# A state-space image tower on eight cores: the moving operands of three matmuls without their zero padding

## The chip, the cores and the metric

The kernel runs on the 8 NeuronCores of one Trainium2 chip. Each core takes 4 of the 32 images, 64 tokens in all, and every weight; nothing is exchanged between cores. The metric is the device time in microseconds of the slowest core.

## What is computed

The reference, cut to its core (float32 throughout; `_layernorm` is the usual one, with or without gain and bias):

```python
h = patches(x) @ W.T + b                      # 32 images, 16 tokens, 192 features
def mamba_layer(x):                           # d_inner 384, 16 states, rank 12
    xin, z = split(x @ inw.T, 2)
    xc = silu(conv4_causal(xin, convw) + convb)
    dt, Bs, Cs = split(xc @ xpw.T, [12, 28])
    dt = softplus(dt @ dtw.T + dtb)
    h_t = exp(dt * A) * h_{t-1} + dt * xc * Bs    # scan over the 16 tokens
    y = (sum_n h_t[n] * Cs[n] + xc * Dp) * silu(z)
    return y @ outw.T
r = h
for l in range(4):
    r = layernorm(mamba_layer(r), g[l], b[l]) + r
h = layernorm(h + r)
h = layernorm(h + moe(h))                     # 8 experts, top 2, 192 -> 768 -> 192, gelu
```

## The kernel before

Each engine has one hand-written list of instructions, and semaphores alone order the engines among each other. Activations lie transposed: features on the partitions, the core's 64 tokens (`NTOK`) along the free dimension. The 384 inner features are three chunks (`C`) of 128 partitions, the 192 model features two halves (`DK`, 96 partitions). All these matmuls are float32, which the chip does in two passes; each pass is a weight load and a matmul of its own in the trace.

Ahead of the layers, `tok` embeds the patches and transposes them into `xT`. A layer then runs on TensorE in this order (lines 497 to 521):

- `in_proj_conv` (L344) and `in_proj_gate` (L352): 6 chunks by 2 halves, each `in_half` (L341) with 128 columns of `inw_sb` as weights and `xT[:, l, k, :]` as moving operand. The first three chunks (xin) go to banks of their own; VectorE and ScalarE turn them into `xc` by the convolution (L745, L755, L608) and a SiLU (L615). The last three (z) go to `psZ`.
- `x_proj` (L360): `low` (L364) makes the 12 rows of dt's low rank from `xc[:, c, 0:NTOK]`; `b_tokens` (L390) makes B by tokens; `dt_proj` (L383) takes VectorE's copy `dtlow` (L760) as moving operand; `bc` (L368) makes B and C for the broadcasts, with `xc[:, c, :]` moving. VectorE copies that product (L764) and goes on with the softplus (L769 to L780), whose other half runs on ScalarE (L629 to L633).
- `keep_busy(5)`: five matmuls on zeros, whose results nobody reads. Other numbers of them stand ahead of `tok`, behind the last product of a layer and ahead of the router (`BUSY`, L77).
- broadcasts of B and C, transposes of u, outer products (`outer`, L410), the sum over states (`y_sum`, L443), `out_proj` (L453), the residual and the layer norm (L471, L478), from which VectorE writes the next layer's `xT` (L845).

Weights come in over SyncE's queue (L293 to L319), a layer ahead of their use in the first layers; x_proj of a layer waits for three of them (`ld_lay`, L501).

The moving operands `xT`, `xc` and `dtlow` are 128 columns wide (`PAD`), of which 64 are tokens. The other 64 of `xT` and `xc` are set to zero once, at the start (L848, L849); `dtlow` is set to one as a whole (L850), since its last row is the bias row. PE waits for the three memsets on `pads_set` (L338). `in_half`, `bc` and `dt_proj` move all 128 columns, and write 128 columns of PSUM; the readers take the first 64 of each (`z_in`, `dt_in`, L211 and L212).

Of the kernel before, what the change touches and what calls it, by code (L numbers as in the profile page):

```python
# [14 lines left out]
LAYERS = 4  # L15
# [3 lines left out]
RANK = 12  # L19
# [4 lines left out]
NTOK = BC * T  # L24
C = DI // 128
DK = D // 2
# [6 lines left out]
F = 768  # L33
FC = F // 128
HALF = F // 2
PAD = 128
CT = C * NTOK


# [43 lines left out]
def tower_program(nc, patches, tok_w, tok_b, in_w, xp_w, dt_w, out_w, lngb, gtok, smalls, a_log,  # L83
# [8 lines left out]
    with ctx:  # L92
        def sb(name, shape, dt=fp32):
            return ctx.enter_context(nc.sbuf_tensor(name, shape, dt))

        def pb(name, shape, dt=fp32):
            return ctx.enter_context(nc.psum_tensor(name, shape, dt))

        def sem(name):
            return ctx.enter_context(nc.semaphore(name))  # L100
# [19 lines left out]
        xpw_sb = sb("xpw_sb", [128, LAYERS, C, 128])  # L120

        dtw_sb = sb("dtw_sb", [RANK + 1, LAYERS, DI])
# [8 lines left out]
        eps_col = sb("eps_col", [128, 1])  # L131


        xT = sb("xT", [DK, LAYERS, 2, PAD])
        xTb = sb("xTb", [DK, 2, NTOK])
        acc = sb("acc", [128, C, NTOK])
        xc = sb("xc", [128, C, PAD])
        sz = sb("sz", [128, C, NTOK])
        xd = sb("xd", [128, C, NTOK])
        dtlow = sb("dtlow", [RANK + 1, PAD])  # L140
        BCf = sb("BCf", [128, NTOK])
        BCs = sb("BCs", [128, NTOK], bf16)
        rem = sb("rem", [128, NTOK])
# [58 lines left out]
        psX2, psZ = pb("psX2", [128, 512]), pb("psZ", [128, 512])  # L202

        psB = pb("psB", [128, 2, 512])

        psY, psO = pb("psY", [128, 512]), pb("psO", [128, 512])
        xin_bank = (psC[:, 0, :], psC[:, 1, :], psX2[:, :])
        tok_out = psO[0:NTOK, 0:D]

        nT = (psZ[0:DK, 0:NTOK], psX2[0:DK, 0:NTOK])  # L210
        z_in = psZ[:, 0:C * PAD].rearrange("p (c n) -> p c n", c=C)[:, :, 0:NTOK]  # L211
        dt_in = psX2[:, 0:C * PAD].rearrange("p (c n) -> p c n", c=C)[:, :, 0:NTOK]  # L212
        y_in = psY[:, 0:CT].rearrange("p (c n) -> p c n", c=C)
        bT_out = psO[0:NTOK, 0:NB_PE]
        uT_out = psO[0:NTOK, 0:C * 128].rearrange("p (c n) -> p c n", c=C)
# [31 lines left out]
        zeros_set, pads_set, misc_set, dA_zero = sem("zeros_set"), sem("pads_set"), sem("misc_set"), sem("dA_zero")  # L247
# [41 lines left out]
        with nc.Block() as block:  # L289
# [36 lines left out]
            def _(pe):  # L326
                def tok():

                    for half in range(2):
                        pe.wait_ge(ld_tok[half], (LDTOK, 16)[half])  # L330
                        for j in range(half * PC // 2, (half + 1) * PC // 2):
                            mm = pe.matmul(tok_out, pat_sb[:, j, :], tokw_sb[:, j, :], start=(j == 0), stop=(j == PC - 1))
                    mm.then_inc(tok_mm, 1)
                    pe.wait_ge(ld_eye, 16)
                    for k in range(2):
                        pe.wait_ge(xt0_done, k + 1)
                        pe.transpose(nT[k], xt0[:, k * DK:(k + 1) * DK], ident[0:NTOK, 0:NTOK]).then_inc(tokT_mm, 1)
                    pe.wait_ge(pads_set, 3)  # L338

                def in_half(l, dst, e, k):  # L340
                    return pe.matmul(dst, inw_sb[:, l % 2, k, e * 128:(e + 1) * 128], xT[:, l, k, :],  # L341
                                     start=(k == 0), stop=(k == 1))

                def in_proj_conv(l):  # L344

                    for c, k in IN_ORDER:
                        pe.wait_ge(xT_done, 2 * l + k + 1)
                        mm = in_half(l, xin_bank[c][:, 0:PAD], c, k)
                        if k == 1:
                            mm.then_inc(xin_mm, 1)  # L350

                def in_proj_gate(l):  # L352
                    if l == 0:
                        pe.wait_ge(ld_gate, 16)
                    for c in range(C):
                        for k in range(2):
                            mm = in_half(l, psZ[:, c * PAD:(c + 1) * PAD], C + c, k)
                    mm.then_inc(z_mm, 1)

                def x_proj(l):  # L360

                    def low(c):
                        pe.wait_ge(xc_done, C * l + c + 1)
                        return pe.matmul(psB[0:RANK, 0, 0:NTOK], xpw_sb[:, l, c, 0:RANK], xc[:, c, 0:NTOK],  # L364
                                         start=(c == 0), stop=(c == C - 1))

                    def bc(c):
                        return pe.matmul(psB[:, 1, 0:PAD], xpw_sb[:, l, c, :], xc[:, c, :],  # L368
                                         start=(c == 0), stop=(c == C - 1))

                    low(0)
                    low(1)
                    low(2).then_inc(dtlow_mm, 1)
                    b_tokens(l)
                    dt_proj(l)
                    bc(0)
                    bc(1)
                    bc(2).then_inc(bc_mm, 1)

                def dt_proj(l):  # L380
                    pe.wait_ge(dtlow_done, l + 1)
                    for c in range(C):
                        mm = pe.matmul(psX2[:, c * PAD:(c + 1) * PAD], dtw_sb[:, l, c * 128:(c + 1) * 128],  # L383
                                       dtlow[:, :], start=True, stop=True)
                    mm.then_inc(dt_mm, 1)

                def b_tokens(l):

                    for c in range(C):
                        mm = pe.matmul(bT_out, xc[:, c, 0:NTOK], xpw_sb[:, l, c, 2 * NST + NB_DVE:3 * NST],  # L390
                                       start=(c == 0), stop=(c == C - 1))
                    mm.then_inc(bT_mm, 1)
# [101 lines left out]
                pe.wait_ge(zeros_set, 1)  # L494
                keep_busy(BUSY["tok"])
                tok()
                for l in range(LAYERS):
                    pe.wait_ge(ld_in[l], 16)
                    in_proj_conv(l)
                    in_proj_gate(l)  # L500
                    pe.wait_ge(ld_lay[l], LDLAY)  # L501
                    keep_busy(BUSY["x_proj"])
                    x_proj(l)
                    keep_busy(BUSY["broadcasts"])
                    B_rows(l)
                    u_transposes(l)
                    C_rows(l)
                    y_skip(l)
                    for step, i in PE_ORDER:
                        if (step, i) == ("Y", Y_ORDER[1]):  # L510
                            if l < LAYERS - 1:
                                gain_rows(l)
                            else:
                                residual_transposes()
                        dict(P=outer, Y=y_sum)[step](l, i)
                    out_proj(l)
                    if l < LAYERS - 1:
                        residual_in(l)
                        keep_busy(BUSY["norm"])
                        norm_out(l)  # L520
                        keep_busy(BUSY["in_proj"])
# [4 lines left out]
                for k in range(2):  # L526
                    mm = pe.transpose(psO[0:DK, 256 + k * NTOK:256 + (k + 1) * NTOK], hpad[0:NTOK, k * DK:(k + 1) * DK],
                                      ident[0:NTOK, 0:NTOK])
# [6 lines left out]
                for k in range(2):  # L535
                    mm = pe.matmul(psO[:, 256:256 + E], hT[0:DK, k, :], wr_sb[:, k, :], start=(k == 0), stop=(k == 1))
# [199 lines left out]
            def _(dve):  # L736
# [108 lines left out]
                        dve.tensor_copy(xT[:, l + 1, k, 0:NTOK], nT[k]).then_inc(xT_done, 1)  # L845

                dve.memset(zeros[:, :], 0.0).then_inc(zeros_set, 1)  # L847
                dve.memset(xT[:, :, :, NTOK:PAD], 0.0).then_inc(pads_set, 1)  # L848
                dve.memset(xc[:, :, NTOK:PAD], 0.0).then_inc(pads_set, 1)  # L849
                dve.memset(dtlow[:, :], 1.0).then_inc(pads_set, 1)  # L850
                dve.memset(dA[:, :], 0.0).then_inc(dA_zero, 1)
                dve.memset(eps_col[:, :], EPS).then_inc(misc_set, 1)
# [238 lines left out]
```

## Time and profile before

| | |
|---|---|
| median of 3 runs | 144.17 us (143.56 to 144.76) |
| the profiled execution | 143.41 us |
| its span, slowest core (core 5) | 141.6 us |
| the cores' spans | 138.6 to 141.6 us |
| mean granted TensorE clock, by core | 0.931 (core 1) to 0.988 (core 7); core 5: 0.966 |
| busy, share of the span, core 5 | PE 87%, weight loads 62%, DVE 57%, ACT 47%, POOL 38% |
| the chain that ended last, by engine | PE 65%, DVE 12%, DMA 10%, ACT 8%, issue 2% |

Engines are PE (TensorE's matmuls), PEld (its weight loads, which overlap the matmuls), DVE (VectorE), ACT (ScalarE), POOL (GpSimd) and SP (SyncE, which issues most DMAs). Times are microseconds from the span's start, unless marked ns. The granted clock is the share of its full speed that TensorE was given; it has two levels, 1.2 and 2.4 GHz, which read 0.5 and 1.0. In the page's row of it, each digit is one of 40 equal slices, in tenths, 9 standing for 0.9 and more. The chain of waits is followed back from the last instruction: at each step to what released it, or to the instruction before it on its engine.

### The profile page before, as it was taken

The page shows a single profiled execution, that of the slowest core. Times are in us where ns is not written, and L with a number is a line of the kernel's source. Part 1 is how long each engine was busy: PE and PEld are TensorE (multiplying, and loading weights), DVE is VectorE, ACT ScalarE, POOL GpSimd, SP SyncE. Part 2 cuts the span into 40 slices and gives each one's busy share as a digit, 9 for nine tenths or more (in the row PEclk, how much of TensorE's full clock was granted, in tenths as well). Part 3 has the DMA queues.
Part 4 walks back from the last instruction along what each step waited for, and adds up shares of the span by engine and source line. Part 5 has one row for each costly group of instructions (what it writes and reads, how often), then busy time and mean ns, then how long its engine had stood idle before and what let it go on. Part 6 is the DMA issues. An engine that isn't in the chain of part 4 may idle for free.

```text
span 141.6 us, 2510 instructions; the slowest of 8 cores (138.6 to 141.6 us)
## 1 busy us (share of the span) xinstructions
PE 123.0 (87%) x869; PEld 88.5 (62%) x869; DVE 81.2 (57%) x212; ACT 66.8 (47%) x199; POOL 54.1 (38%) x82
## 2 busy tenths in 40 slices
PE   7688298899899599899779989968999999999970
PEld 2257194788587389768568967747884444656640
DVE  5515007996463899546499934469975473212131
ACT  0304723981347688056498506749811174225201
POOL 0001127994015999111699802369950000000000
PEclk9999757999999999999999999999999999999996
DMA  3855996000007689999999999000000000000000
GB/s 87 228 138 114 223 264 166 5 2 2 0 0 192 151 244 281 269 234 223 238 237 225 241 238 229 18 2 5 0 0 0 0 5 0 0 0 0 5 0 14
DMA packets 5748, 15.15 MB, mean 107 GB/s; under 512 B 1412, under 2 KB 2880, under 8 KB 5736
## 3 DMA queue, kind: packets, MB, share of 16 engines
q1 hardware_dynamic: 4936, 14.61, 42.5%
q10 hardware_dynamic: 800, 0.38, 1.4%
q8 instruction: 7, 0.11, 0.4%
q14 instruction: 5, 0.04, 0.1%
HBM read 14.94 MB, written 0.05 MB: 106 GB/s over the span
## 4 chain that ended last, share of the span: by engine, by line
PE 65%; DVE 12%; DMA 10%; ACT 8%; issue 2%; SPq 1%; DVEq 0%
PE psY L443 16%; PE psY L569 6%; DMA inw_sb<-in_in_w_dram 6%; ACT dA L642 4%; PE psX L410 4%; DMA outw_sb<-in_out_w_dram 4%; PE psB L548 4%; PE psC L548 4%; PE psY L492 4%; PE psO L453 3%; PE psB L368 3%; PE psX L383 3%; PE psB L410 3%; DVE acc L755 2%; PE psC L341 2%; PE psB L364 2%
## 5 line engine op out<-in xcount | busy, mean ns | idle before, releaser
L443 PE MATMUL psY<-hs,ident 128*128 128x192 f32 x128 | 23.9, 337 | 0.0
L996 POOL TENSOR_TENSOR hs<-hs,Cb 128x384 f32<-128x384 f32 x24 | 23.3, 993 | 0.0
L443 PEld LDWEIGHTS psY<-hs,ident 128*128 128x128 f32 x128 | 20.3, 189 | 2.1 <-DVE hs L809 0.7
L642 ACT ACTIVATE dA<-dt,na_sb 128x60 f32<-128x60 f32 x72 | 17.9, 333 | 7.9 <-DVE dt L780 7.9
L492 PE MATMUL psY<-zeros 128*128 128x512 bf16 x66 | 19.2, 428 | 1.0 <-DVE zeros L847 1.0
L987 POOL TENSOR_TENSOR dtA<-dt,na_sb 128x384 f32<-128x384 f32 x20 | 16.4, 843 | 0.3
L671 ACT ACTIVATE lnv<-mv,eps_col 64x1 f32<-64x1 f32 x6 | 1.8, 297 | 26.9 <-DVE mv L822 26.9
L492 PEld LDWEIGHTS psY<-zeros 128*128 128x128 bf16 x66 | 6.8, 109 | 8.4 <-issue 3.0
L800 DVE TENSOR_TENSOR_SCAN hs<-dA,psZ 128x384 f32<-128x384 f32 x12 | 11.3, 943 | 0.4
L800 DVE TENSOR_TENSOR_SCAN hs<-dA,psX 128x384 f32<-128x384 f32 x12 | 11.2, 937 | 0.0
L648 ACT ACTIVATE dA<-dtA 128x360 f32<-128x360 f32 x20 | 9.5, 497 | 2.5 <-POOL dtA L987 2.3
L569 PE MATMUL psY<-wo_sb,hs 128*64 128x192 f32 x96 | 9.0, 330 | 0.0
L1005 POOL TENSOR_TENSOR xTb<-xT,lngb_sb 96x128 f32<-96x128 f32 x4 | 1.6, 394 | 18.0 <-DVE xT L845 17.4
L569 PEld LDWEIGHTS psY<-wo_sb,hs 128*64 128x64 f32 x96 | 6.5, 136 | 2.1 <-issue 1.4
L800 DVE TENSOR_TENSOR_SCAN hs<-dA,psB 128x384 f32<-128x384 f32 x8 | 7.5, 941 | 0.1
L933 DVE TENSOR_SCALAR dtA<-dA,gateP 128x384 f32<-128x384 f32 x8 | 3.4, 420 | 7.1 <-ACT dA L712 7.1
L410 PE MATMUL psX<-Bd,uT 64*128 64x128 f32 x48 | 7.0, 280 | 0.0
L410 PEld LDWEIGHTS psX<-Bd,uT 64*128 64x128 f32 x48 | 5.9, 187 | 0.9 <-issue 0.9
L1013 POOL TENSOR_TENSOR xd<-xc,sm_sb 128x192 f32<-128x192 f32 x4 | 2.0, 511 | 11.6 <-ACT xc L615 11.6
L940 DVE COPY hs<-psZ 128x384 f32<-128x384 f32 x4 | 2.2, 556 | 7.0 <-PE psZ L560 7.0
L341 PE MATMUL psZ<-xT,inw_sb 96*128 96x128 f32 x48 | 6.0, 275 | 0.0
L453 PE MATMUL psO<-outw_sb,yg 128*64 128x192 f32 x24 | 4.7, 331 | 1.5 <-DVE yg L817 1.5
(151 smaller groups left out, 220.6 us busy)
## 6 DMA issues: line engine op xcount, KB each, us to landing
wi_sb<-in_wi_dram SPq DMA_DIRECT2D x8, 576.0 KB, 18.7
wo_sb<-in_wo_dram SPq DMA_DIRECT2D x8, 576.0 KB, 21.3
inw_sb<-in_in_w_dram SPq DMA_DIRECT2D x3, 576.0 KB, 7.4
outw_sb<-in_out_w_dram SPq DMA_DIRECT2D x4, 288.0 KB
xpw_sb<-in_xp_w_dram SPq DMA_DIRECT2D x4, 192.0 KB
tokw_sb<-in_tok_w_dram SPq DMA_DIRECT2D x2, 288.0 KB, 6.4
inw_sb<-in_in_w_dram SPq DMA_DIRECT2D x2, 288.0 KB, 8.0
pat_sb<-in_patches_dram ACTq DMA_DIRECT2D x1, 192.0 KB, 3.9
```

The costliest lines, as they stand in the source:

```text
L341: return pe.matmul(dst, inw_sb[:, l % 2, k, e * 128:(e + 1) * 128], xT[:, l, k, :], start=(k == 0), stop=(k == 1))
L410: mm = pe.matmul(by_state(dBu(i), i)[:, c, :, :], uT[:, c, :], Bd[:, n0:n0 + NU[i], :], start=True, stop=True)
L443: mm = pe.matmul(y_in, ident[:, :], by_state(unit(hs, i), i)[:, :, n, :], start=False, stop=last, skip_group_check=True)
L453: mm = pe.matmul(psO[0:NTOK, 0:D], yg[:, c, :], outw_sb[:, l, c, :], start=(c == 0), stop=(c == C - 1))
L492: pe.matmul(bank[:, :], zeros[:, :], zeros[:, 0:1].to_broadcast([128, 512]), start=True, stop=True)
L548: mm = pe.matmul(up_bank[p % 2][half][o * NTOK:(o + 1) * NTOK, 0:HALF], hT[0:rows, k, 0:NTOK], wi_sb[0:rows, 2 * p + o, k, half * HALF:(ha ...
L569: mm = pe.matmul(down[o * NTOK:(o + 1) * NTOK, :], hgT[:, p % 2, f, o * NTOK:(o + 1) * NTOK], wo_sb[:, 2 * p + o, f, :], start=(p == 0 and ...
L642: a = act.activation(seqs(by_state(unit(dA, i), i)[:, c, n, :])[:, :, 1:T], seqs(dt[:, c, :])[:, :, 1:T], ACT.Exp, scale=na_sb[:, l, c, U0 ...
L648: act.activation(seqs(unit(dA, i))[:, :, 1:T], seqs(unit(dtA, i))[:, :, 1:T], ACT.Exp).then_inc(dA_done, 1)
L800: dve.tensor_tensor_scan(unit(hs, i), unit(dA, i), dBu(i), 0.0, ALU.mult, ALU.add).then_inc(scan_done, 1)
L987: pool.tensor_tensor(by_state(unit(dtA, i), i), dt[:, :, :].unsqueeze(2).to_broadcast([128, C, n, NTOK]), na_sb[:, l, :, n0:n0 + n].unsque ...
L996: pool.tensor_tensor(by_state(unit(hs, i), i), by_state(unit(hs, i), i), Cb[:, m0:m0 + n, :].unsqueeze(1).to_broadcast([128, C, n, NTOK]), ...
```

## The change

`xT`, `xc` and `dtlow` become 64 columns wide and the zero padding goes. in_proj (24 passes a layer), the B and C product (6) and dt_proj (6) move 64 columns, not 128; their outputs in `psZ` and `psX2` lie next to each other, 64 columns apart. Two memsets at the start go, and PE's wait on `pads_set` counts one memset, not three. The weights, the number of instructions on TensorE and their order stay.

```diff
-        xT = sb("xT", [DK, LAYERS, 2, PAD])
+        xT = sb("xT", [DK, LAYERS, 2, NTOK])
...
-        xc = sb("xc", [128, C, PAD])
+        xc = sb("xc", [128, C, NTOK])
...
-        dtlow = sb("dtlow", [RANK + 1, PAD])
+        dtlow = sb("dtlow", [RANK + 1, NTOK])
...
-        z_in = psZ[:, 0:C * PAD].rearrange("p (c n) -> p c n", c=C)[:, :, 0:NTOK]
-        dt_in = psX2[:, 0:C * PAD].rearrange("p (c n) -> p c n", c=C)[:, :, 0:NTOK]
+        z_in = psZ[:, 0:CT].rearrange("p (c n) -> p c n", c=C)[:, :, 0:NTOK]
+        dt_in = psX2[:, 0:CT].rearrange("p (c n) -> p c n", c=C)[:, :, 0:NTOK]
...
-                    pe.wait_ge(pads_set, 3)
+                    pe.wait_ge(pads_set, 1)
...
-                        mm = in_half(l, xin_bank[c][:, 0:PAD], c, k)
+                        mm = in_half(l, xin_bank[c][:, 0:NTOK], c, k)
...
-                            mm = in_half(l, psZ[:, c * PAD:(c + 1) * PAD], C + c, k)
+                            mm = in_half(l, psZ[:, c * NTOK:(c + 1) * NTOK], C + c, k)
...
-                        return pe.matmul(psB[:, 1, 0:PAD], xpw_sb[:, l, c, :], xc[:, c, :],
+                        return pe.matmul(psB[:, 1, 0:NTOK], xpw_sb[:, l, c, :], xc[:, c, :],
...
-                        mm = pe.matmul(psX2[:, c * PAD:(c + 1) * PAD], dtw_sb[:, l, c * 128:(c + 1) * 128],
+                        mm = pe.matmul(psX2[:, c * NTOK:(c + 1) * NTOK], dtw_sb[:, l, c * 128:(c + 1) * 128],
...
-                dve.memset(xT[:, :, :, NTOK:PAD], 0.0).then_inc(pads_set, 1)
-                dve.memset(xc[:, :, NTOK:PAD], 0.0).then_inc(pads_set, 1)
                 dve.memset(dtlow[:, :], 1.0).then_inc(pads_set, 1)
```

## Rows read from the trace of the kernel before

**Rows 1.** Page, slowest core: span, and granted clock in 40 slices (tenths).

```profile
span 141.6 us, 2510 instructions; the slowest of 8 cores (138.6 to 141.6 us)
...
PEclk9999757999999999999999999999999999999996
```

**Rows 2.** Chain in order of time, core 5, layer 1: start us, us, what.

```profile
39.37 1.06 PE psC L341 x8
...
42.34 0.73 PE psB L364 x6
...
43.52 0.86 PE psX L383 x6
44.38 0.88 PE psB L368 x6
45.28 0.23 DVE BCf L764
```

**Rows 3.** The same view in layer 0.

```profile
11.12 5.66 DMA outw_sb<-in_out_w_dram
...
16.83 0.81 PE psB L364 x6
...
18.38 1.58 PE psX L383 x6
19.95 1.59 PE psB L368 x6
```

**Rows 4.** Instructions in order of time, weight loads of low, dt_proj, logits: start, us, what.

```profile
42.61 0.28 PEld L364 LDWEIGHTS psB<-xc,xpw_sb 128*12 128x12 f32 x4 [0.18 <-ACT xc L615]
...
43.45 0.74 PEld L383 LDWEIGHTS psX<-dtlow,dtw_sb 13*128 13x128 f32 x6
...
112.57 0.41 PEld L536 LDWEIGHTS psO<-wr_sb,hT 96*128 96x128 f32 x3
```

**Rows 5.** One line's instructions (L364, L368, L536), duration ns min/median/max.

```profile
L364 PEld LDWEIGHTS psB<-xc,xpw_sb x24: 88/91/143, 16.8 to 90.2; 128*12 128x12 f32 x24
L364 PE MATMUL psB<-xc,xpw_sb x24: 216/222/314, 16.8 to 90.3; 128*12 128x64 f32 x24
...
L368 PE MATMUL psB<-xc,xpw_sb x24: 275/275/582, 19.9 to 92.4; 128*128 128x128 f32 x24
...
L536 PEld LDWEIGHTS psO<-wr_sb,hT x4: 189/190/192, 112.3 to 112.8; 96*128 96x128 f32 x4
```

**Rows 6.** Instructions in order of time, VectorE at the start.

```profile
0.98 0.48 DVE L848 MEMSET xT<- 96x512 f32 x1
...
10.01 0.41 DVE L858 COPY xt<-psO 64x96 f32<-64x96 f32 x2 [4.41 <-PE psO L332]
```

**Rows 7.** Page, row of the granted clock, core 1 and then core 3.

```profile
PEclk9999559999995999999599999869999999999996
...
PEclk9999757999996999999999999869999999999996
```

**Rows 8.** Busy time by stretch, core 1 (stretch, length, engines, PEclk, DMA share, GB/s).

```profile
36.20:41.70 5.50, 5.36 (x47) 4.70 (x47) 2.39 (x13) 3.47 (x10) 1.90 (x3) 1.00 0.24 68
41.90:45.10 3.20, 3.11 (x17) 1.32 (x16) 2.18 (x7) 1.14 (x5) 2.02 (x6) 0.50 0.84 220
```

**Rows 9.** Chain in order of time, cores 4, 1 and 3: first in_proj group of layers 1, 2.

```profile
36.45 1.05 PE psC L341 x8
...
60.14 1.05 PE psC L341 x8
...
36.29 1.05 PE psC L341 x8
...
60.26 1.05 PE psC L341 x8
...
37.92 1.06 PE psC L341 x8
...
62.11 1.05 PE psC L341 x8
```

## What the change should do to the time

> **What bounds the kernel now.** I read the page first. The profiled execution has a span of 141.6 us, and its row of the granted clock is near full but for layer 0 [rows 1]; with what lies around the span it took 143.41 us, 0.76 us under the median of the runs shown (144.17), so a sum made against it is carried to the median at the end. Then I read the chain in order of time, because the change touches only three kinds of matmul and what counts is where these stand in it. In layer 1 of the slowest core it goes through in_proj's first eight passes, VectorE's convolution, the SiLU, low, b_tokens, dt_proj, the B and C product, and VectorE's copy of that [rows 2]. (A float32 matmul is two passes, each with its own weight load, so the three matmuls of dt_proj show as x6.) All three touched products lie on the path, in every layer. In layer 0 it is different: there the chain comes from a DMA that lands at about 16.8 us, and the same x_proj passes then take 1.58 and 1.59 us in place of 0.86 and 0.88 [rows 2, 3]. That is the granted clock, which is low in the first layer of this core and full after it [rows 1].
>
> **The change part by part.**
>
> *Moved columns.* in_proj has 24 passes a layer, dt_proj 6, the B and C product 6; all go from 128 moving columns to 64. Does a pass then follow the last one sooner? The view of instructions in order of time gives the spacing: a row of n weight loads that lasts t, less the duration of the last load, over n-1. The logits' matmul, which moves only 8 columns but loads 128 weight columns like the touched products, has three loads in 0.41 us with 0.19 for the last: 110 ns. dt_proj's six loads, of the same width, last 0.74 us: with the same 0.19, again 110 ns, at 128 moving columns. low, which moves 64 columns and loads only 12, has four in 0.28 us with 0.09 for the last: 63 ns [rows 4, 5]. So with 128 float32 weight columns the spacing is set by the load, and 8 moving columns do not make it shorter; 64 will not either. I take no gain in spacing. What does get shorter is the last matmul of each group, which nothing follows: 275 ns at 128 columns and 222 ns at 64, by the medians of the B and C product and of low [rows 5], so 53 ns.
>
> On the path that happens twice a layer: at the end of in_proj's passes for the convolution (VectorE waits for them), and at the end of the B and C product (VectorE's copy waits). dt_proj's own end frees ScalarE 53 ns earlier too, but the copy behind the B and C product is the later of the two in the chain, and that product starts no sooner because the loads set its start; so dt_proj counts nothing by itself. Three layers by 2 by 53 ns are 0.32 us. In layer 0 in_proj lies under the DMA wait and counts nothing (without that cover 0.05 to 0.11 us); the B and C product ends there at the low clock, at twice 53 ns: 0.11 us. Together 0.42 us gained. The bounds: nothing at the lower end; at the upper end the case in which spacing follows the columns, which is a rival below.
>
> *The memsets.* Two go from VectorE, the longer (512 elements a partition) 0.48 us from 0.98 us on; xc's has 192 elements. VectorE later sits idle for 4.41 us before its first copy at 10.01 us [rows 6]. Worth nothing; without that cover under 1 us. The wait for three pads becomes a wait for one, satisfied just as early.
>
> *Denser tiles.* dt_in, z_in, xT and xc are read without a step over the padding, with the same number of elements. I take nothing; no row tells the two layouts apart, so a few hundredths of a microsecond a layer stay open either way. No DMA, queue or other wait is touched.
>
> *The granted clock.* This is the part that costs. In layers 1 to 3 the slowest core keeps its clock [rows 1], but others don't: core 1 shows three low stretches after layer 0, core 3 two [rows 7]. They are not random in place. On core 1 the clock is 1.00 from 36.2 to 41.7 us, where TensorE goes through in_proj, low, b_tokens and dt_proj, and 0.50 (the lower level, 1.2 GHz) from 41.9 to 45.1 us, right behind them, with the B and C product under way [rows 8]; it is so again in its layers 2 and 3, and on core 3 in layers 1 and 3 [rows 7]. All cores run the same instructions, and this stretch is where the clock falls already: in five of 24 core-layers. It is a thin stretch: low fills 12 output columns, b_tokens moves 8, dt_proj uses 13 rows. The padded columns are most of the rest. A layer's in_proj, low, b_tokens, dt_proj and B and C product move 24x128 + 6x64 + 6x8 + 12x128 = 5040 columns in about 6 us; after the change 24x64 + 6x64 + 6x8 + 12x64 = 2736, and the stretch lasts as long as before since loads set the spacing. I expect that most cores then lose the clock once in each of layers 1 to 3, the slowest among them, and some of them earlier in the stretch. The Trainium skill (TensorE: Matmul & The Clock Gate, "HAM oscillation — how this bites in real kernels") names thin matmuls, whose bursts leave TensorE without work, as a case in which the clock gate closes again, and padding as one remedy. The five falls agree with that as far as they go; no run here yet shows that these columns are what matters.
>
> What a fall costs is read from layer lengths, from one layer's first in_proj group to the next one's: 23.69 us on core 4 without a fall (36.45 to 60.14), 23.97 on core 1 and 24.19 on core 3 with one [rows 9]. So 0.28 to 0.50 us, 0.39 in the middle, where it comes during the B and C product. Where it comes before dt_proj, both products run at the low level: layer 0's 1.58 and 1.59 us against 0.86 and 0.88 [rows 2, 3], 1.43 us more; and from low on, 16.83 to 21.54 against 42.34 to 45.26, 1.8 us more, the upper bound for one layer. The lower bound is nothing (the fall comes behind the product, where TensorE waits anyway). Which it is hangs on the moment in each core. With eight cores and the slowest setting the time, I take one early fall (1.43) and two late ones (2 x 0.39): 2.21 us.
>
> Sum: 2.21 - 0.42 = 1.79 us longer. Against the profiled execution 143.41 + 1.79 = 145.20; against the median 144.17 + 1.79 = 145.96. Part of the distance between the two may be falls that some executions already pay on their slowest core, which then are not paid twice; I take 145.8.
>
> **The rivals.** *The clock stays as it is.* For it: 19 of 24 core-layers hold now, and TensorE is no more idle than before, since its weight loads and instructions stay. Against: the falls sit just where these columns are thinnest. Then only the 0.42 us is left: 144.17 - 0.42 = 143.75.
>
> *Spacing follows the moved columns* (this ends faster). With 63 ns in place of 110 ns a pass, the path would save 8 passes ahead of the convolution and 12 in dt_proj and the B and C product: 20 x 47 ns = 0.94 us a layer, 2.8 us in three layers, and in layer 0 12 passes at twice that, 1.1 us: 144.17 - 3.9 = 140.3. It decides if a 64-column pass with 128 weight columns is spaced by clearly under 100 ns. The logits' row, at 8 columns, speaks straight against it. By the Trainium skill (TensorE: Matmul & The Clock Gate, "Back-to-back issue gap") an isolated matmul's gap goes with the moving columns, 27 ns less for 64 fewer at full clock; by that the 20 passes would save some 0.5 us a layer, an estimate, and the row of the logits disagrees with it here.
>
> *The clock falls early in every layer.* Three times 1.8 us less 0.42: 149.2. For it: layer 0 shows that low stretches of twice the length occur. Against: in layers 1 to 3 each fall so far is short, because the filler matmuls behind the B and C product follow.
>
> **How the numbers follow.** The forecast (falls in most layers, mixed in place) gets 0.60, with its own range 144.6 to 147.2; the clock as it is 0.29; spacing by columns 0.06; early falls everywhere 0.05. The forecast's own range lies partly within 1% of 144.17 (up to 145.61), about what a measurement of this kernel can tell from no change: I put 0.45 of its 0.60 above that. So slower 0.45 + 0.05 = 0.50, within 1% 0.15 + 0.29 = 0.44, faster 0.06. The range takes in the unchanged clock and leaves out the two outer rivals: 143.5 to 147.2.
>
> **What would show it.** The loads of dt_proj still last about 0.74 us for six at full clock; the touched matmuls read about 222 ns, not 275. The row of the granted clock shows a low slice in each of layers 1 to 3 on most cores. Where it does, dt_proj's or the B and C product's six passes take up to 1.6 us and the layer is longer than 23.69 us; where it doesn't, a layer is 23.58 us. If the clock row looks as before, the main step is wrong; if the six loads last 0.4 us, the spacing step is.

## The result, and the profile after

The changed kernel takes 147.5 us (median of 6 runs, 147.21 to 148.31) where the kernel before took 144.0 in the same job: a ratio of 1.0264, 95% interval 1.0217 to 1.0311. Measured once more in a later job it was 1.0263 (1.0208 to 1.0319). The ratios here and below compare only executions in the faster of two states that the chip shows with any kernel, so a ratio need not equal that of the two medians, which are over all runs. So the change is slower by 2.6%, some 3.8 us; the prediction had 145.8 us, 1.6 above its median, and a range that ended at 147.2.

The page of the changed kernel, slowest core (core 7): span, and the row of the granted clock. They answer to [rows 1].

```profile
span 145.6 us, 2508 instructions; the slowest of 8 cores (142.4 to 145.6 us)
...
PEclk9959556999965999999569999658999999999997
```

Before, the slowest core's clock was low in layer 0 alone. Now three more stretches are low, one in each of layers 1 to 3, and this is so on all eight cores: 24 of 24 core-layers, where it was 5. Many are longer, too. Busy time by stretch on core 0 (columns as in [rows 8]):

```profile
42.50:49.10 6.60, 6.51 (x42) 4.34 (x41) 4.06 (x11) 3.81 (x15) 4.79 (x10) 0.50 0.92 249
66.40:73.00 6.60, 6.51 (x33) 4.60 (x34) 2.58 (x10) 3.06 (x8) 3.52 (x8) 0.50 1.04 273
90.30:100.30 10.00, 9.91 (x63) 7.58 (x63) 4.91 (x17) 5.71 (x17) 5.30 (x10) 0.50 0.00 1
```

Each of these stretches reads 0.50 from end to end, 6.6 us twice and then 10 us, against 3.2 us on core 1 before [rows 8]. Of the 24 low stretches 16 are longer than 5 us, and 8 are as short as before; before, none in these layers was longer. The chain in order of time on core 7 shows what they cost (answers to [rows 2]):

```profile
20.48 0.23 DVE BCf L763
...
38.73 0.98 PE psC L340 x8
...
43.25 1.47 PE psX L382 x6
44.72 1.49 PE psB L367 x6
46.23 0.22 DVE BCf L763
...
64.00 1.00 PE psC L340 x8
...
68.09 1.07 PE psX L382 x6
69.16 1.49 PE psB L367 x6
...
89.12 1.00 PE psC L340 x8
...
110.73 1.20 PE psO L452 x6
```

And the same view of the kernel before, on its slowest core:

```profile
21.57 0.23 DVE BCf L764
...
106.78 1.20 PE psO L453 x6
```

Layers 1 and 2 last 25.27 and 25.12 us from in_proj to in_proj, where 23.69 us was the length without a fall [rows 9]. From layer 1's in_proj to layer 3's out_proj it is 110.73 - 38.73 = 72.00 us; on the slowest core before, 106.78 - 39.37 = 67.41 us [rows 2]. That is 4.59 us more. Core 7 started layer 1 0.64 us sooner than that core, and what follows layer 3 is the same within 0.05 us: 4.59 - 0.64 + 0.05 = 4.0 us, the difference of the two spans. So nearly all of the loss lies in layers 1 to 3. Layer 0 lost something as well: from VectorE's copy (BCf) to layer 1's in_proj it is 18.25 us, against 17.80 before. A head start of 1.09 us at that copy hides this, and 0.88 of it is luck: on core 7 of this execution x_proj's weights had landed by 15.95 us, on core 5 before by 16.83 [rows 3]. The other 0.21 us are the shorter ends of dt_proj and of the product at the low clock.

One thing is new that the change has no name for. VectorE's instructions in order of time, core 7:

```profile
32.21 0.95 DVE L799 TENSOR_TENSOR_SCAN hs<-dA,psZ 128x384 f32<-128x384 f32 x1 [0.51 <-DVE psZ L789]
...
87.56 0.41 DVE L836 SCALAR_TENSOR_TENSOR cent<-psO,mv,gain_sb 64x192 f32<-64x192 f32 x1 [0.49 <-DVE mv L821]
```

VectorE sits idle for 0.51 us ahead of a scan in layer 0 and for 0.49 us ahead of `centre` (L836) in layer 2, with no other engine to wait for. All eight cores show both gaps; the kernel before has neither on any core.

### The profile page after: what moved, and what is told of

Its sections match the earlier page's. It is cut to its first block, busy times and chain, and to the rows that moved or that the text cites. A ratio compares the mean times of both kernels' runs of the same rounds, so it can differ in the third digit from the quotient of the medians.

```text
span 145.6 us, 2508 instructions; the slowest of 8 cores (142.4 to 145.6 us)
## 1 busy us (share of the span) xinstructions
PE 131.8 (91%) x869; PEld 94.6 (65%) x869; DVE 80.1 (55%) x210; ACT 66.5 (46%) x199; POOL 54.2 (37%) x82
## 4 chain that ended last, share of the span: by engine, by line
PE 66%; DVE 13%; DMA 9%; ACT 5%; issue 3%; SPq 1%; DVEq 0%; POOL 0%; POOLq 0%
PE psY L442 13%; PE psY L568 6%; DMA inw_sb<-in_in_w_dram 5%; PE psX L409 4%; PE psB L367 4%; PE psX L382 4%; PE psC L547 4%; PE psB L547 4%; DMA outw_sb<-in_out_w_dram 4%; PE psO L452 3%; PE psY L491 3%; PE psB L409 2%; PE psB L363 2%; ACT dA L641 2%; PE psC L340 2%
## 5 line engine op out<-in xcount | busy, mean ns | idle before, releaser
L491 PE MATMUL psY<-zeros 128*128 128x512 bf16 x66 | 22.1, 479 | 1.0 <-DVE zeros L846 1.0
L491 PEld LDWEIGHTS psY<-zeros 128*128 128x128 bf16 x66 | 7.8, 127 | 9.5 <-issue 5.2
L763 DVE COPY BCf<-psB 128x64 f32<-128x64 f32 x4 | 0.9, 224 | 10.7 <-PE psB L367 10.7
L340 PE MATMUL psZ<-xT,inw_sb 96*128 96x64 f32 x48 | 6.5, 288 | 0.0
L367 PE MATMUL psB<-xc,xpw_sb 128*128 128x64 f32 x24 | 6.2, 430 | 0.0
```

The costliest lines, as they stand in the source:

```text
L367: return pe.matmul(psB[:, 1, 0:NTOK], xpw_sb[:, l, c, :], xc[:, c, :], start=(c == 0), stop=(c == C - 1))
L491: pe.matmul(bank[:, :], zeros[:, :], zeros[:, 0:1].to_broadcast([128, 512]), start=True, stop=True)
```

## The experiments

Theories. *Clock*: fewer moved columns cost the granted clock, and that is the loss. *Layout*: the dense tiles cost the time. *Stall*: VectorE's list of instructions is two memsets shorter, and the gaps that come with it are part of the loss. A fourth question is which of the three products matters. In the table, "product" is the B and C product. A "fall" below is one low stretch of the granted clock in layers 1 to 3, counted over the eight cores of the profiled execution; the length of layers 1 to 3 runs from in_proj to the last out_proj, as above, and is a mean over the cores.

| kernel | moved columns: in_proj / dt_proj and product | ratio to before (95%) | falls | layers 1 to 3, us |
|---|---|---|---|---|
| before | 128 / 128 | 1 | 5 | 67.65 |
| after | 64 / 64 | 1.0264 (1.0217 to 1.0311) | 24 | 71.01 |
| e1 | 128 / 64 | 0.9952 (0.9924 to 0.9981) | 4 | 67.17 |
| e2 | 64 / 128 | 1.0241 (1.0189 to 1.0293) | 24 | 71.33 |
| e3 (second job) | 64 / 64, two memsets | 1.0186 (1.0113 to 1.0259) | 24 | 70.31 |
| e4 | 128 / 128, dense tiles read twice | 1.0040 (1.0003 to 1.0076) | 3 | 67.61 |
| e5 | 64 / 64, fillers | 1.0052 (0.9960 to 1.0144) | 1 | 67.91 |
| e7 | 96 / 96 | 0.9993 (0.9928 to 1.0059) | 8 | 67.53 |
| e8 | 128 / 128, memsets on GpSimd | 1.0037 (0.9956 to 1.0118) | 2 | 67.77 |
| e9 | 128 / 64, fillers | 1.0037 (0.9948 to 1.0127) | 1 | 67.08 |
| e10 | 128 / 64, fillers moved | 0.9779 (0.9716 to 0.9842) | 0 | 67.06 |
| e11 | 128 / 64, five fillers | 0.9787 (0.9693 to 0.9881) | 0 | 67.06 |

**e1: only in_proj padded.** Against the changed kernel:

```diff
-        xT = sb("xT", [DK, LAYERS, 2, NTOK])
+        xT = sb("xT", [DK, LAYERS, 2, PAD])
...
-                        mm = in_half(l, xin_bank[c][:, 0:NTOK], c, k)
+                        mm = in_half(l, xin_bank[c][:, 0:PAD], c, k)
...
+                dve.memset(xT[:, :, :, NTOK:PAD], 0.0).then_inc(pads_set, 1)
+                dve.memset(spare[:, 1:2], 0.0).then_inc(pads_set, 1)
```

(and `z_in` and in_proj's gate columns in the same way.)

> in_proj moves 128 columns again (xT padded with zeros), the B and C product and dt_proj stay at 64; VectorE starts with as many memsets as the kernel before. Clock theory: the columns of the stretch are 4272 of the 5040 before, so the granted clock falls in clearly fewer layers than after the change, and the time is 144.3 to 145.5 us. Layout rival (dense xc, dtlow and dt_in cost the time): most of the loss stays, 145.5 to 146.8 us. Stall rival (VectorE's two 0.5 us gaps after the change come from its shorter list of instructions): the gaps are gone here.

142.98 us, ratio 0.9952, below every expectation: 4 falls, and the layers without one are shorter than before. The chain in order of time on its slowest core:

```profile
39.19 1.05 PE psC L342 x8
...
62.77 1.05 PE psC L342 x8
...
86.35 1.05 PE psC L342 x8
```

23.58 us from in_proj to in_proj, 0.11 under the 23.69 of [rows 9]. So with in_proj padded, the padding of xc and dtlow held no clock, and without it a layer gains.

**e2: only dt_proj and the product padded.** The same edit, on `xc` and `dtlow` in place of `xT`.

> The B and C product and dt_proj move 128 columns again (xc and dtlow padded), in_proj stays at 64; as many memsets as before. Clock theory: 3504 columns of 5040, so falls in most layers, but less than after the change: 145.5 to 146.8 us. Layout rival (dense xT and z_in cost the time): a loss only if these two are to blame; with both padded back in turn, the two losses would add up to the whole 3.5 us. Stall rival: no 0.5 us gaps on VectorE.

147.04 us, all of the loss and over the upper end expected. Its row of the granted clock on the slowest core:

```profile
PEclk9997557999955999998579999659999999999996
```

In_proj's columns alone bring the whole loss; padding the other twelve passes in their place saves none of it, and these passes run longer once the clock is low (1.59 us for the product's six, against 1.49 after the change). I had counted columns over the whole stretch, as if it didn't matter which, and expected the loss to fall in proportion. That it hangs on in_proj itself is not shown, though: in_proj also has two thirds of the columns taken away, and the falls of before, e1, e7, e2 and after (5, 4, 8, 24, 24) order by the sum as well. No run tells the two apart.

**e3: the changed kernel with two small memsets.**

```diff
+                dve.memset(spare[:, 0:1], 0.0).then_inc(pads_set, 1)
+                dve.memset(spare[:, 1:2], 0.0).then_inc(pads_set, 1)
                 dve.memset(dtlow[:, :], 1.0).then_inc(pads_set, 1)
```

> The changed kernel with two memsets of one column each put back on VectorE at the start, so that its list of instructions is as long as before. Stall rival: both 0.5 us gaps of VectorE go (behind L789 in layer 0 and ahead of L836 in layer 2), and 0.4 to 0.8 us with them: 146.7 to 147.1 us. Clock theory alone: the falls of the clock stay, 147.2 to 147.7 us.

Both gaps are gone. The first job gave 145.61 us, below either expectation and 1.9 us under the change's own first runs, too far apart to be the gaps by their length; so I ran it again beside the change.

> The changed kernel once more, on the same chip as e3_again, to size VectorE's gaps. Clock theory: 2 to 3% over the kernel before, falls in nearly all of 24 core-layers, the two 0.5 us gaps on VectorE.

> e3 once more, beside the changed kernel on one chip. If the two gaps cost what they take on the path, it is 0.2 to 0.7 us under the changed kernel; e3's first runs were 1.9 us under the change's own first runs, on another chip. If it is 1 us or more under it here too, the gaps cost more than their own length.

On one chip it is 1.0263 with the gaps and 1.0186 without. The two intervals overlap; the middle of the difference is 0.8%, 1.1 us. All 24 falls are there in both. So the stall is real and the smaller part; the totals do not settle its price better than that, and the traces of e8 below put it at some 0.6 us.

**e4: dense tiles, read twice.** The operand is `xT[:, l, k, :].unsqueeze(1).to_broadcast([DK, 2, NTOK])`, and so for `xc` and `dtlow`; the second 64 columns of each output go where the padding's went, so PSUM keeps its old spacing.

> The tiles xT, xc and dtlow stay dense (64 columns), but in_proj, the B and C product and dt_proj read them twice, so that 128 columns move, the second 64 to columns of PSUM that nobody reads; two small memsets on VectorE as in e3. Clock theory: falls as rare as before the change, 143.7 to 144.6 us. Layout rival: as e3, 146.5 us or more, since the tiles that are read are the dense ones. If zeros count for less than data in the columns, the clock would fall less than before: 143.4 to 143.9 us.

143.91 us, ratio 1.0040, 3 falls, layers as before. The layout rival falls for xT, xc and dtlow: the same dense tiles, with the columns back, cost 0.4% at the middle of the interval and not 2.6%. For the outputs, which are dense in PSUM only after the change, e5 answers. And the second 64 columns hold tokens here, zeros before: for the clock that made no difference that these falls show (3 against 5).

**e5: the changed kernel with fillers.** With e3's two memsets, and

```diff
-                    keep_busy(BUSY["x_proj"])
+                    keep_busy(3 if l > 0 else 0)
```

> The changed kernel with the two small memsets (as e3) and, in layers 1 to 3, three fillers (matmuls on zeros that nobody reads) between in_proj and x_proj. The moved columns of in_proj, dt_proj and the B and C product stay at 64. Clock theory: the fillers keep the granted clock up, so the layers without a fall last 23.6 us plus what three fillers of 0.21 us take beyond TensorE's 0.3 us of idle time there, 23.9 to 24.0 us, and the time is 143.8 to 144.8 us. Rival (a thin in_proj costs by itself, through its own passes): the layers get longer by 0.3 us on top of what e3 shows, 146 us or more.

The thin passes stay thin, and the clock stays. Core 4, row of the granted clock and the chain in order of time:

```profile
PEclk9997557999999999999999999999999999999999
```

```profile
36.82 0.99 PE psC L341 x8
...
60.56 0.99 PE psC L341 x8
...
84.30 0.99 PE psC L341 x8
```

23.74 us a layer on seven cores, in place of up to 25.4 after the change: three fillers of 0.21 us, partly in idle time, buy back up to 1.7 us. On the eighth core the clock fell once, in layer 1, and that layer took 26.62 us; this execution is the longest of the four. The median, 144.9 us, is 0.1 above the range expected; the ratio, 1.0052 with an interval that holds 1, is within reach of the kernel before. That interval still touches the one of e3, the same kernel without the fillers (1.0186); the layers keep the two apart: layers 1 to 3 take 67.53 to 67.56 us on the seven cores, 69.34 to 71.58 on the eight cores of e3. This is the run that shows the clock to be the cause, since only work that computes nothing was added. The full-clock loads in it also settle the spacing; weight loads of core 4 in order of time:

```profile
36.70 0.97 PEld L341 LDWEIGHTS psC<-xT,inw_sb 96*128 96x128 f32 x8 [0.18 <-issue]
...
41.05 0.74 PEld L383 LDWEIGHTS psX<-dtlow,dtw_sb 13*128 13x128 f32 x6
```

Six loads in 0.74 us at 64 moved columns, as in [rows 4] at 128.

**e7: 96 columns.** `PAD = 96` in the kernel before.

> The kernel before with PAD = 96: all three products move 96 columns, everything else as before. Clock theory: between the two, 144.2 to 146.0 us, with falls in about half of the core-layers. If there were a step in the cost of a pass between 64 and 128 columns, the spacing of in_proj's weight loads would leave 110 ns; the clock theory expects 110 ns.

143.45 us, no different from before; 8 falls, where I had expected about 12 and some loss. What a layer gains by shorter ends (23.61 us where the clock holds) goes against three falls more.

**e8: the two memsets on GpSimd.** The kernel before, with `dve.memset` of the paddings of `xT` and `xc` made `pool.memset` at the head of GpSimd's list.

> The kernel before, but the memsets of the two paddings run on GpSimd, so that VectorE's list of instructions is two shorter, as after the change; all products move 128 columns. Stall theory: VectorE shows the two 0.5 us gaps (behind L789 in layer 0, ahead of L836 in layer 2 of the changed kernel; the same places here) on every core, and the time is 0.2 to 0.8 us over the kernel before, with the clock as before: 143.6 to 144.4 us. If the gaps come from dense tiles or the low clock, there are none here and the time is that of before.

Both gaps appear, with padded tiles, all columns and hardly a fall:

```profile
32.51 0.95 DVE L800 TENSOR_TENSOR_SCAN hs<-dA,psZ 128x384 f32<-128x384 f32 x1 [0.51 <-DVE psZ L790]
...
85.69 0.41 DVE L837 SCALAR_TENSOR_TENSOR cent<-psO,mv,gain_sb 64x192 f32<-64x192 f32 x1 [0.49 <-DVE mv L822]
```

So they hang on the length of VectorE's list, not on the tiles or the clock. Both lie on the path. The chain in order of time on core 0, which loses no clock in layers 1 to 3:

```profile
20.88 0.23 DVE BCf L764
...
39.12 1.05 PE psC L341 x8
...
62.81 1.05 PE psC L341 x8
...
86.72 1.05 PE psC L341 x8
```

Layer 2's in_proj groups are 23.91 us apart, 0.22 over [rows 9]. From the copy in layer 0 to layer 1's in_proj it is 18.24 us, and 18.18 to 18.26 on all eight cores; before it is 17.78 to 17.85 on seven of eight (18.13 on the eighth, core 6). That is 0.4 us more, and with layer 2 some 0.6 us for both gaps. The total, 1.0037 with an interval that holds 1, agrees with that and is too blunt to show it.

**e9 to e11: e1 with fillers.** If the clock is the price, layer 0's x_proj, at the low clock since before the change [rows 3], should gain as well. e9 adds, against e1:

```diff
-                    pe.wait_ge(ld_lay[l], LDLAY)
-                    keep_busy(BUSY["x_proj"])
+                    keep_busy(10 if l == 0 else 1)
+                    pe.wait_ge(ld_lay[l], LDLAY)
```

> e1 (in_proj 128 columns, dt_proj and the B and C product 64) with fillers: ten in layer 0 between in_proj and the wait for its weights, where TensorE sits idle for 2 to 3 us, and one in each of layers 1 to 3, in 0.3 us of idle time. Clock theory: layer 0's x_proj runs at full clock (about 0.9 us for dt_proj's six passes and for the product's, in place of 1.5), and layers 1 to 3 lose the clock nowhere: 1 to 1.8 us under e1, 141.2 to 142.0 us. If layer 0's low clock is hidden behind its weights or ends up elsewhere, no gain over e1: 142.7 to 143.3 us.

A miss in the total (144.49 us, 1.0037), though seven cores of the profiled execution have spans of 137.0 to 138.8 us. TensorE's instructions in order of time on the eighth, 142.9 us:

```profile
6.45 1.19 PE L333 MATMUL psO<-tokw_sb,pat_sb 128*64 128x192 f32 x6 [1.44 <-DMA tokw_sb<-in_tok_w_dram]
8.83 2.18 PE L333 MATMUL psO<-tokw_sb,pat_sb 128*64 128x192 f32 x6 [1.19 <-DMA tokw_sb<-in_tok_w_dram]
...
12.31 2.04 PE L342 MATMUL psC<-xT,inw_sb 96*128 96x128 f32 x8 [0.45 <-ACT xT L687]
...
17.56 3.09 PE L493 MATMUL psY<-zeros 128*128 128x512 bf16 x10
20.58 0.51 PE L365 MATMUL psB<-xc,xpw_sb 128*12 128x64 f32 x6
```

There the embedding waited twice for its weights, the clock fell, in_proj ran at half speed, and ten fillers held x_proj up for 3 us. e10 puts four more fillers ahead of the embedding, two between its halves, and six in place of ten in layer 0; e11 keeps the embedding and has five.

> e9 with its fillers placed by what its slowest core showed (clock lost while the embedding waits for its weights, then fillers run at the low clock): four more fillers ahead of the embedding, two between its halves, six in place of ten in layer 0's wait for weights, one in each later layer. Clock theory: no core loses the clock in layer 0, the slowest core gains what the others gained in e9: 1 to 1.8 us under e1, 141.2 to 142.2 us. If the arrival of the weights sets the slowest core, it is 142.5 to 143.3 us.

> e9 with five fillers in place of ten in layer 0 and the embedding as before. Clock theory: the cores whose embedding loses no clock gain as in e9; where it does, fewer fillers at the low clock cost 2 us less than in e9: 142 to 143.2 us, e10 below it.

142.15 and 142.33 us, the medians of all six runs of each, 1.4 and 1.2% under the kernel before (144.12). The ratios, 0.9779 and 0.9787, rest on the three shorter runs of each, so how much is gained stays open between 1 and 2%. Neither kernel has a fall in layers 1 to 3, and the two can't be told apart. e10 on a core whose weights came early, layer 0 in the chain (answers to [rows 3]):

```profile
10.12 4.16 DMA outw_sb<-in_out_w_dram
14.32 0.51 PE psB L367 x6
...
15.27 0.81 PE psX L386 x6
```

dt_proj takes 0.81 us there and not 1.58. But three of e10's eight cores still lose the clock in layer 0, where none was expected to. On the slowest, core 1, the weights landed only at 17.44 us, and dt_proj and the product took 1.25 and 1.49 us.

## Why the prediction was wrong in size

- *The direction and the mechanism* held: the clock falls behind the thinned stretch, in 24 of 24 core-layers where "most" was said; e5 shows that the clock is what costs, e4 that the layout is not. The prediction said that its five falls agree with the thin matmuls of the Trainium skill (TensorE: Matmul & The Clock Gate, "HAM oscillation — how this bites in real kernels"), whose bursts leave TensorE without work. They agree in the thinness alone: TensorE was busy for 5.36 of the 5.50 us ahead of the fall [rows 8].
- *The price of the falls* is the step that failed: "I take one early fall (1.43) and two late ones (2 x 0.39): 2.21 us". On the slowest core the three layers took 4.59 us more together, 4.4 without the 0.22 of VectorE's gap: twice the term. A single early fall was priced about right: layer 1 took 1.58 us more, 25.27 against 23.69. But all three were early there (dt_proj at 1.47, 1.07 and 1.47 us in place of 0.81 at the full clock), and no late and cheap ones were among them. The fault is in the argument against the third rival, "in layers 1 to 3 each fall so far is short, because the filler matmuls behind the B and C product follow". That was read from layers whose in_proj was full. With all 36 passes thin, 16 of the 24 low stretches are longer than 5 us, and run over dt_proj, the product and what follows. Short ones do remain: core 6's layers 1 and 2 take 23.79 and 23.93 us. But the slowest core sets the time, three cores of eight have three long falls each, and even the mean over the cores rose by 3.36 us (67.65 to 71.01). The truth lies between the forecast (145.8) and that rival (149.2).
- *The columns counted alike* were a second fault, which the total hides. 1536 of the 2304 columns taken away were in_proj's, and taking these alone does all the harm (e2); the other 768 could go for nothing and gain (e1). Whether that is in_proj's place or its share stays open.
- *Spacing by the load* held: 0.74 us for six loads at 64 columns (e5). By the Trainium skill (TensorE: Matmul & The Clock Gate, "Back-to-back issue gap") the gap of an isolated matmul shrinks with the columns, while in a stream of loads and matmuls both set the spacing; here it is the load's, and the rival that let it follow the columns falls.
- *The shorter ends* held, and were too small by one. in_proj's group is 0.99 us, not 1.05, and the product's 0.82, not 0.88. But dt_proj's, which "counts nothing by itself", also ends 0.05 us sooner (0.81, not 0.86), and the product's first load follows it: so e1 gains 0.11 us a layer with in_proj untouched. The sign I named for it was wrong as well: the touched matmuls' records still read 275 ns in in_proj (median), not 222, and the gain shows in the chain alone.
- *The memsets*, "worth nothing", were not. Their own time was hidden as said, but taking them off VectorE's list brought two gaps of 0.5 us (e3, e8), some 0.6 us of them on the path (0.4 in layer 0, 0.22 in layer 2).
- *The dense tiles* at nothing: e4 and e5 agree, with ratios of 1.0040 and 1.0052.

## What to carry to other kernels

Where the weight load sets a pass's spacing (110 ns here at 64 moved columns and at 128), padded moving columns cost only at the end of a group (0.05 to 0.06 us), and can be what holds TensorE's clock; before taking such padding away, look on all cores for places where the clock falls already, and take it from one product at a time. The price of a fall read from today's rows can be too low, for a change that thins the stretch can also lengthen the fall, as it did in 16 of 24 here. And a wait with nothing to do ahead of a product can be worth filling: e10 gained 1.4 to 2.2% by that and by thinning the two short products alone, while ten fillers in place of five lost it again (e9 against e11). The Trainium skill (TensorE: Matmul & The Clock Gate, "HAM oscillation — how this bites in real kernels") names padding as a remedy for thin matmuls whose bursts end in a wait for a DMA. Here TensorE had no such wait ahead of the fall [rows 8], and padding in_proj held the clock all the same (e1, e2); with that in place, e1 shows no use of it for the two others.

## What the hardware showed beside it

Two memsets fewer at the head of VectorE's list moved its instructions up by two places, and two gaps of 0.51 and 0.49 us appeared at fixed instructions, on all eight cores, the same after the change and in e8. Two memsets more and they were gone (e3). Why these places, no run here shows. And a low stretch can last 10 us at 0.50 in a layer where TensorE is busy nearly throughout: it was busy for 9.91 of 10.00 us on core 0 and still had the low clock. Why it lasted so long, no run here shows.
